# Half-tile cross softmax, a reordered last cross step, and a later wait for the output weights in a decoder layer

## The diff under test

In self-attention, TensorE no longer waits for the last output weights before its first step but in front of the first `project_out`. The remainders of output weight units 12 and 14 (VectorE) and 13 and 15 (GpSimd) are made inside step 0 instead of ahead of it, and the transposes of the normed keys of tile 1 stand behind a projection in step 0.

In cross-attention, softmax is done in two halves (two tiles each) in every step: masks, maxima, shift, exponential, sum, reciprocal and division are now twice as many instructions of half the size. `project_out` waits for its own half of the split attention output. The probabilities of the last step are transposed inside the `project_out` of the step before it; the last step's second `weigh` writes into the banks T instead of O; and the LayerNorm of the first four tiles comes wholly after that step's output split, with its 16 transposes behind output tile 2. The stream of SyncE is unchanged.

```diff
@@ -342,6 +342,9 @@
                     pe.wait_ge(q_lo, 3)
+                if i == 0:
+                    for m in range(2):
+                        pe.wait_ge(w_lo[m], NU // 2)
                 for c in range(C):
@@ -369,7 +372,8 @@
                     turn_att(i - 1)
-                turn_k(i + 1)
+                if i > 0:
+                    turn_k(i + 1)
                 if two:
@@ -441,8 +447,6 @@
             pe.wait_ge(v_clipped, 1)
-            for m in range(2):
-                pe.wait_ge(w_lo[m], NU // 2)
             for i in range(NT - 1):
@@ -732,6 +736,8 @@
                 row_max_of(i, 1)
+                if i == 0:
+                    weights_lo((12, 14))
                 if two:
@@ -835,7 +841,6 @@
             first(1, chain0)
-            weights_lo((12, 14))
             dve.wait_ge(bias_in, 16)
@@ -940,6 +945,8 @@
                 spread_q(i + 1)
+                if i == 0:
+                    weights_lo((13, 15))
                 if two:
@@ -973,7 +980,6 @@
             split_x(2)
-            weights_lo((13, 15))
             for i in range(NT - 1):
@@ -1135,6 +1141,14 @@
             return j % RING, j // RING
+
+        def part(u):
+
+            return probs[:, 2 * u:2 * u + 2, :, :, :].rearrange("p t r b k -> p (t r b) k")
+
+        def rows_of(u):
+
+            return slice(2 * HG * u, 2 * HG * (u + 1))
@@ -1230,33 +1244,33 @@
 
-            def turn(s):
-                pe.wait_ge(probs_done, s + 1)
-                for u in range(2):
+            def turn(s, us=range(2)):
+                for u in us:
+                    pe.wait_ge(probs_done, 2 * s + u + 1)
                     for t in (2 * u, 2 * u + 1):
                         for r in range(2):
                             col = (t % 2) * 256 + r * 128
                             last = nc.tensor.transpose(T[u][:, col:col + P], probs[:, t, r, :, :], ident[:])
                     last.then_inc(pt_done, 1)
 
-            def weigh(s, u, par):
+            def weigh(s, u, par, banks=O):
                 pe.wait_ge(pt_lo, 2 * s + u + 1)
                 pe.wait_ge(v_lo, s + 1)
                 for t in range(2):
                     for i, (lv, lp) in enumerate(((1, 0), (0, 1), (0, 0))):
                         for b in range(2):
                             rows = slice(b * S, (b + 1) * S)
-                            if t == 0 and i == 0:
+                            if t == 0 and i == 0 and banks is O:
                                 wait(pe, o_lo, 4 * s + 2 * u + b - 1)
-                            last = nc.tensor.matmul(O[b][:, t * 256:(t + 1) * 256], v[lv][rows, par, 2 * u + t, :],
+                            last = nc.tensor.matmul(banks[b][:, t * 256:(t + 1) * 256], v[lv][rows, par, 2 * u + t, :],
                                                     pt[lp][rows, u, t, :], start=(i == 0), stop=(i == 2))
                 last.then_inc(pv_done, 1)
 
-            def project_out(s, g, more):
+            def project_out(s, g, more, turns=False):
                 pe.wait_ge(w_lo, PER * g + HG)
-                pe.wait_ge(o_lo, 4 * s + 4)
                 for t in range(TH):
-
+                    if t % 2 == 0:
+                        pe.wait_ge(o_lo, 4 * s + t + 2)
                     if t < 2 and more:
@@ -1267,14 +1281,16 @@
                         turn_scores(s + 1)
-                    elif t == 0:
-                        nt2.turn(pe, EARLY[2:], BANKS)
-
-            def step(s, g, hf, more=True, first=False):
+                    elif t == 2 and not more:
+                        nt2.turn(pe, EARLY, BANKS)
+                    if t >= 2 and turns:
+                        turn(s + 1, [t - 2])
+
+            def step(s, g, hf, more=True, first=False, turns=False):
                 g1, hf1 = (g, 1) if hf == 0 else (g + 1, 0)
                 if more:
                     project_q(s + 1, g1, hf1)
-                turn(s)
+                    turn(s)
                 if first:
@@ -1284,14 +1300,12 @@
                     project_v(s + 1, g1, hf1)
-                weigh(s, 1, hf)
+                weigh(s, 1, hf, O if more else T)
                 if more:
                     scores(s + 1, (0, 1))
                     turn_v(s + 1)
                     scores(s + 1, (2, 3))
-                else:
-                    nt2.turn(pe, EARLY[0:2], BANKS)
-                project_out(s, g, more)
+                project_out(s, g, more, turns)
@@ -1305,7 +1319,7 @@
                 step(2 * g + 1, g, 1)
-            step(2 * G - 2, G - 1, 0)
+            step(2 * G - 2, G - 1, 0, turns=True)
             step(2 * G - 1, G - 1, 1, more=False)
@@ -1358,8 +1372,10 @@
             def exps(s):
-                act.wait_ge(shifted, s + 1)
-                nc.scalar.activation(probs[:], probs[:], ACT.Exp).then_inc(exp_done, 1)
+                for u in range(2):
+                    act.wait_ge(shifted, 2 * s + u + 1)
+                    v = probs[:, 2 * u:2 * u + 2, :, :, :]
+                    nc.scalar.activation(v, v, ACT.Exp).then_inc(exp_done, 1)
...
@@ -1397,7 +1413,7 @@
                     v_out(s + 1)
-                out_split(s, 1)
+                out_split(s, 1, O if more else T)
                 if more:
@@ -1445,32 +1461,28 @@
 
-            def out_split(s, u):
+            def out_split(s, u, banks=O):
                 for b in range(2):
                     dve.wait_ge(o_hi, 4 * s + 2 * u + b + 1)
-                    lo(out_cols(ot[1], u, b), O[b][:, :].rearrange("p (t h s) -> p t h s", t=2, h=HG),
+                    lo(out_cols(ot[1], u, b), banks[b][:, :].rearrange("p (t h s) -> p t h s", t=2, h=HG),
                        out_cols(ot[0], u, b), o_lo)
 
-            def mask_scores(s):
+            def mask_scores(s, u):
                 wait(dve, pt_done, 2 * s)
-                for u in range(2):
-                    dve.wait_ge(scores_done, 2 * s + u + 1)
-                    rows = probs[:, 2 * u:2 * u + 2, :, :, :].rearrange("p t r b k -> p (t r b) k")
-                    nc.vector.scalar_tensor_tensor(rows, T[u][:, :].rearrange("p (n k) -> p n k", k=S), DK ** -0.5,
-                                                   mask[:].unsqueeze(1).broadcast_to([P, 2 * HG, S]),
-                                                   ALU.mult, ALU.add).then_inc(masked, 1)
-
-            def row_maxima(s):
-                dve.wait_ge(masked, 2 * s + 2)
-                nc.vector.tensor_reduce(mx[:], probs[:].rearrange("p t r b k -> p (t r b) k"), AX.X,
-                                        ALU.max).then_inc(row_max, 1)
-
-            def invert(s):
-                dve.wait_ge(exp_done, s + 1)
-                nc.vector.tensor_reduce(den[:], probs[:].rearrange("p t r b k -> p (t r b) k"), AX.X,
-                                        ALU.add).then_inc(summed, 1)
-                dve.wait_ge(summed, s + 1)
-                nc.vector.reciprocal(den[:], den[:]).then_inc(inverse, 1)
+                dve.wait_ge(scores_done, 2 * s + u + 1)
+                nc.vector.scalar_tensor_tensor(part(u), T[u][:, :].rearrange("p (n k) -> p n k", k=S), DK ** -0.5,
+                                               mask[:].unsqueeze(1).broadcast_to([P, 2 * HG, S]),
+                                               ALU.mult, ALU.add).then_inc(masked, 1)
+
+            def row_maxima(s, u):
+                dve.wait_ge(masked, 2 * s + u + 1)
+                nc.vector.tensor_reduce(mx[:, rows_of(u)], part(u), AX.X, ALU.max).then_inc(row_max, 1)
+
+            def invert(s, u):
+                dve.wait_ge(exp_done, 2 * s + u + 1)
+                nc.vector.tensor_reduce(den[:, rows_of(u)], part(u), AX.X, ALU.add).then_inc(summed, 1)
+                dve.wait_ge(summed, 2 * s + u + 1)
+                nc.vector.reciprocal(den[:, rows_of(u)], den[:, rows_of(u)]).then_inc(inverse, 1)
@@ -1479,34 +1491,33 @@
             def step(s, hf, first=False, more=True):
-                mask_scores(s)
-                if not first:
-                    add_out(s - 1, 1 - hf, (0,))
-                row_maxima(s)
+                for u in range(2):
+                    mask_scores(s, u)
+                    row_maxima(s, u)
+                    if u == 0 and not first:
+                        add_out(s - 1, 1 - hf, (0,))
                 if first:
                     q_split(s + 1, (0, 1))
                 else:
-                    add_out(s - 1, 1 - hf, (1, 2))
-                invert(s)
+                    add_out(s - 1, 1 - hf, (1,))
+                invert(s, 0)
+                invert(s, 1)
                 if not first:
+                    add_out(s - 1, 1 - hf, (2,))
                     add_out(s - 1, 1 - hf, (3,))
                 if more:
                     q_split(s + 1, (2, 3) if first else range(HG))
-                else:
-                    dve.wait_ge(y_added, 4 * s)
-                    nt2.stats(dve, EARLY)
                 probs_split(s)
                 if more and not first:
                     k_split(s + 1)
```

(23 more changed lines are left out.)

## The program it belongs to

```python
x = layernorm(x + self_attention(x))        # 32 heads of 16, q and k layer-normed, ALiBi, causal
x = layernorm(x + cross_attention(x, ctx))  # 32 query heads of 128 over 8 K/V heads, causal
x = layernorm(x + experts(x))               # top 2 of 8 experts, relu(x @ W_e + b_e), mean
```

```python
scores = q @ k.T * scale                    # plus ALiBi bias in the first
probs  = softmax(where(causal, scores, -inf))
out    = (probs @ v) @ W_out.T              # Wout in the first, Wd in the second
```

## Baseline

| what | value |
|---|---|
| median of 3 runs (lowest to highest) | 980.13 us (978.21 to 984.7) |
| profiled execution: its own time, its span | 977.36 us, 975.6 us |
| busy share: TensorE, VectorE, ScalarE, GpSimd | 95%, 55%, 44%, 38% |
| mean granted TensorE clock over the span | 0.983 |
| TensorE busy, 24 to 36 us; granted clock | 0.14 of 12 us; 0.68 |
| granted clock, 36 to 42 us (`scores(0)`) | 0.50 |
| TensorE busy, 752 to 760 us (last cross step) | 2.28 and 0.98 of 4 us each |
| granted clock, 756 to 760, 760 to 768, 768 to 772 us | 0.85, 0.50, 0.87 |
| longest waits of TensorE | 12.4 us in L292, 5.9 us in L59 at the start, 1.9 us in L1251 |
| GpSimd in the first self-attention step | two shifts of 1.91 us, V remainder 1.31, K remainder 1.28, K spread 3.75, Q remainder 1.42 |

### Its profile

One profiled execution on the slowest core, in us unless ns is written; L12 is line 12 of the kernel. 1 busy time (PEld: TensorE's weight loads), 2 busy tenths in 40 slices (PEclk: granted clock), 3 DMA queues, 4 the chain that ended last, 5 costly groups with the idle time before them and its releaser, 6 DMA issues. The chain is left out here.

```text
span 975.6 us, 14456 instructions
## 1 busy us (share of the span) xinstructions
PE 930.6 (95%) x5184; PEld 758.3 (78%) x5184; DVE 533.8 (55%) x918; ACT 430.5 (44%) x789; POOL 365.9 (38%) x358
## 2 busy tenths in 40 slices
PE   7499999998999999999999999999999799999994
PEld 5488887887788888888888888888887678888883
DVE  6788889785434443443443444344345656555546
ACT  6466667745442433434345245335324214333323
POOL 5577778851513403402412332232132302223312
PEclk9799999999999999999999999999999799999998
DMA  9311110301301101101201201111020041111002
GB/s 337 115 34 33 34 34 23 87 23 56 87 22 44 51 15 43 65 0 43 65 0 43 65 18 48 42 43 43 11 76 11 1 175 44 44 43 43 1 0 86
DMA packets 25546, 49.94 MB, mean 51 GB/s; under 512 B 3488, under 2 KB 3488, under 8 KB 25120
## 3 DMA queue, kind: packets, MB, share of 16 engines
q1 hardware_dynamic: 25504, 49.39, 16.1%
HBM read 43.09 MB, written 2.10 MB: 46 GB/s over the span
## 5 line engine op out<-in xcount | busy, mean ns | idle before, releaser
L1549 POOL TENSOR_TENSOR c_probs<-c_probs,c_mx 128x1024 f32<-128x1024 f32 x16 | 30.5, 1908 | 218.3 <-DVE c_mx L1465 218.3
L1426 DVE TENSOR_TENSOR q_lo<-cR,q_hi 128x512 fp32r<-128x512 f32 x60 | 41.5, 692 | 128.8 <-ACT q_hi L1333 128.8
L59 PE MATMUL cR<-wd_hi,c_ot_lo 128*128 128x512 f32 x256 | 102.2, 399 | 0.0
L59 PE MATMUL eF<-big_hi,x_cols_lo 128*128 128x512 f32 x256 | 99.9, 390 | 1.1 <-PEq L1072 1.1
L61 PE MATMUL cR<-wd_hi,c_ot_hi 128*128 128x512 f32 x256 | 100.7, 393 | 0.0
L60 PE MATMUL cR<-wd_lo,c_ot_hi 128*128 128x512 f32 x256 | 100.4, 392 | 0.0
L61 PE MATMUL eF<-big_hi,x_cols_hi 128*128 128x512 f32 x256 | 99.6, 389 | 0.0
L60 PE MATMUL eF<-big_lo,x_cols_hi 128*128 128x512 f32 x256 | 99.6, 389 | 0.0
L59 PE MATMUL cR<-x_cols_hi,big_lo 128*128 128x512 f32 x240 | 93.7, 391 | 1.5 <-DVE k_lo L1426 1.5
L1333 ACT ACTIVATE q_hi<-cR 128x512 fp32r<-128x512 f32 x60 | 35.9, 598 | 132.0 <-PE cR L61 132.0
L61 PE MATMUL cR<-x_cols_hi,big_hi 128*128 128x512 f32 x240 | 93.7, 391 | 0.0
(11 more groups left out here) (262 smaller groups left out, 2320.1 us busy)
## 6 DMA issues: line engine op xcount, KB each, us to landing
raw<-in_w_q SPq DMA_DIRECT2D x32, 256.0 KB, 2.7
raw<-in_w_d SPq DMA_DIRECT2D x32, 256.0 KB, 2.8
raw<-in_w_e SPq DMA_DIRECT2D x8, 1024.0 KB, 5.4
raw<-in_w_kv SPq DMA_DIRECT2D x16, 256.0 KB, 2.8
v_st<-v_st SPq DMA_DIRECT2D x32, 128.0 KB, 2.3
raw<-in_w_qkv SPq DMA_DIRECT2D x12, 256.0 KB, 4.7
x_tok<-in_x_rows SPq DMA_DIRECT2D x1, 2048.0 KB, 10.7
raw<-in_ctx_cols SPq DMA_DIRECT2D x8, 256.0 KB, 3.7
```

The costliest lines, as they stand in the source:

```text
L59: nc.tensor.matmul(out, ll, rh, start=start, stop=False)
L1426: return nc.vector.tensor_tensor(dst, src, hi.bitcast(F32), ALU.subtract).then_inc(done, 1)
L1549: nc.gpsimd.tensor_tensor(v2, v2, mx[:].unsqueeze(2).broadcast_to([P, 4 * TH, S]), ALU.subtract).then_inc(shifted, 1)
```

## Forecast, written ahead of the run

The prediction took TensorE (95% busy) to bound the kernel, so that only its gaps count. Its terms summed as 980.1 + 5.5 + 2 - 0.5 = about 987 us, with a range of 979 to 993 us.

## On the chip

Change in run time: +1.4%.

The kernel takes 993.1 us (median of 6 runs, 990.76 to 994.72), the kernel before, beside it on the same chip, 978.18 us (6 runs). The ratio is 1.0137, 95% interval [1.0109, 1.0165]: slower, by 14.9 us between the medians and 13.4 us by the ratio. The profiled execution took 992.86 us.

The account below looks back on a forecast made before the run.

Parts of the forecast that it names:

- The main cause that it named: Opening: GpSimd makes units 13 and 15 behind its step 0 work, and SyncE waits for them ahead of the V swap.
- TensorE starts `scores(0)` 7.5 us earlier, but the gain does not last: Opening: without the 12.4 us wait for output weights, `scores(0)` begins near 28.3 us, but a later V swap undoes the gain.
- The swap is issued 5.5 us later, and `weigh(0, 0)` starts as much later: Self-attention step 0: swap moves from 44.8 to about 50.3 us, `weigh(0, 0)` from 50.50 to near 56: 5.5 us lost.
- The sum of GpSimd's work: Step 0: from a row maximum near 35 us, seven durations from 1.28 to 3.75 us lead to 49 us.
- the time from issue to `weigh`: Step 0: the swap was taken to need 5.7 us to reach `weigh(0, 0)`, as read from the kernel before.
- The half clock behind the idle time costs about 2 us: At `weigh(0, 0)`: TensorE, idle some 11 us before it, probably pays the half clock there, about 2 us more.
- The steps between cost nothing: Steps between the opening and the last cross step: they stay full, and halving their softmax costs nothing.
- The last cross step comes out at about zero: Last cross step: 1 us gained, or 1 to 2 us lost if the clock falls in the new gap.
- The new waits: Last cross step: TensorE waits 3.7 us for tile 0's add before output tile 2, some 2 us before tile 3.
- 5.5 + 2 - 0.5 us: Whole kernel: 5.5 us lost by the late swap, 2 us by the half clock, less 0.5 us in the sum.
- The way named for the other side: GpSimd's chain starts earlier, the swap lands nearly as early, the half clock goes, the last step regains 5 us: 973 us.

## Looking back

### Why the prediction was right in direction and too small

It said 987 us, 6.9 us over 980.1; the kernel took 993.1 us beside 978.18, so the forecast loss is less than half of the 14.9 us between the medians, and the time is 0.1 us past the upper end of its range of 979 to 993 us. Slower by over 1% had 0.33 of the chances, less than the 0.57 of within 1%. The main cause that it named is the one that the runs showed: with the first V swap issued ahead of the loads that wait for the late weight remainders, and nothing else altered, the changed kernel took 975.99 us instead of 993.1. SyncE issues in program order: putting the remainders of output weights 13 and 15 behind GpSimd's work of step 0 held back a load, and with it the swap that TensorE needs for its first `weigh`.

- *TensorE starts `scores(0)` 7.5 us earlier, but the gain does not last.* Right: it started 6.7 us earlier (29.19 instead of 35.85 us) and then waited 2.8 and 10.6 us. With only the wait moved and the remainders left early, the kernel took 975.52 us against 978.28, so even then the earlier start was worth 2.8 us, of which the profile shows 1.2 us at the first `weigh`.
- *The swap is issued 5.5 us later, and `weigh(0, 0)` starts as much later.* Right in mechanism, mis-sized: the issue came 6.4 us later and the start 7.9. The sum of GpSimd's work took each duration from the kernel before, where these instructions ran beside little else; now the second shift took 2.35 us instead of 1.91 and the K remainder 1.72 instead of 1.28, beside VectorE's two weight remainders, which took 3.70 us instead of 1.29. And the time from issue to `weigh` was 7.2 us, where 5.7 were forecast. That term was misread: in the kernel before the swap had landed near 48.9 us, 4.1 us behind its first issue, and `weigh(0, 0)` at 50.50 us followed TensorE's own projection. In the changed kernel, with three loads of weights and one of x issued in the 2.1 us ahead of it, each of its transfers took 5.2 us to land instead of 2.3; had they taken 2.3, `weigh(0, 0)` would have started near 55.5 us, an estimate from these numbers, instead of 58.42. So two errors stood against each other, and it is in part luck that the 5.7 us came as near as they did. With the self-attention part of the change alone, behind the same four loads, the transfers took 4.9 us; with the swap put ahead of these loads 2.8 us; and with only the wait moved, so that the loads had landed before, 2.3 us. What slows them behind the loads was not looked into.
- *The half clock behind the idle time costs about 2 us.* Right in kind, and half of the size measured: 4.1 us. From the start of `weigh(0, 0)` to `scores(1)` the same work took 12.15 us instead of 8.07.
- *The steps between cost nothing.* Right for cross-attention: the distance from self-attention's last steps to the last cross step is 0.2 us shorter. Not right for self-attention, where step 5 took 25.4 us instead of 23.2, with a clock that fell around 177 us. It appears with the opening's part of the change alone too (24.95 us), and not where the swap goes ahead (23.31 us). What links a late opening to it was not tested, and each profile is of one execution; it stays open.
- *The last cross step comes out at about zero.* Right: with the cross part alone the kernel took 979.82 us against 978.28, ratio 1.0011 [0.9992, 1.0031]. The new waits were forecast at 3.7 and some 2 us and measured 3.1 and 2.6. That they ate a real gain is shown by a kernel with the cross part alone and the first two adds put forward: 975.1 us. In the changed kernel this stage, from `project_out(14)` to the experts, was 1.5 us longer than before (40.37 us, 38.84 before). The same code took 39.07 us with the swap put forward and 39.06 us with the cross part alone, and the old code of this stage took 38.30 and 37.51 us in two other kernels. So some 1.3 us either way is no cost or gain of the cross part.

The terms that were forecast as 5.5 + 2 - 0.5 us measured 7.9 + 4.1 + 1.5, and 2 us of a dip in step 5 came on top: 15.5 us in the profiled executions. The steps that were mis-sized are thus the swap's way to `weigh` (7.9 us for 5.5), the half clock behind the wait (4.1 for 2) and the steps between, put at nothing (2 us). The way named for the other side, 973 us with the swap nearly as early as before, did not come about, since GpSimd's chain ended at 50.3 us and not earlier.

### What to carry to other kernels

Before work is moved later because its own reader can wait, list every semaphore that it increments and everyone who waits for it: here TensorE could wait for the output weights, but SyncE could not, since the V swap stood behind the loads in its stream. Here the transfer that TensorE waited for belonged ahead of loads that wait for slots: 17.1 us. And when a step's softmax or LayerNorm is reordered, look at which small add frees the bank for the next product; here two adds put forward turned the cross-attention part, worth nothing by itself, into one worth 3 us.

### What the runs showed of the hardware

Some of VectorE's instructions grew several times over while GpSimd worked, even tiny ones. In the kernel before, a 128x2 tensor_scalar and the 128x2 tensor_tensor behind it took 1.18 us each while GpSimd made two weight remainders (29.35 to 31.83 us); in the changed kernel, with GpSimd idle (29.94 to 35.49 us), the same two took 0.17 and 0.16 us. Two 128x512 remainders of VectorE took 3.70 us beside GpSimd's work and 1.29 us beside none. Others did not grow: a 128x1024 tensor_reduce took 1.20 us beside GpSimd's spread of K and 1.22 us with GpSimd idle.

The Trainium skill (SBUF — State Buffer, SBUF: two separate sides) says that a VectorE instruction with two SBUF inputs and a GpSimd instruction that reads SBUF lock one shared pair of ports against each other, for a whole instruction. The trace agrees: the weight remainders of both engines have two SBUF inputs each, and the two 128x2 instructions, started at 29.44 and 30.66 us, ended at 30.62 and 31.84 us, each about when one of GpSimd's two remainders (2.48 us together from 29.35 us) did. The first of them, the tensor_scalar, reads one tensor only and grew as much.

A pause need not be long to cost clock. In the last cross step of the changed kernel TensorE stood still for 3.08 us, after dense work, and the granted clock was 0.59 over 4 us behind it (781 to 785 us), where most matmuls lasted 0.63 instead of 0.39 us. In the kernel before, gaps of 1.88 and 1.51 us with little between them were followed by 0.50 for 8 us (760 to 768 us).
